# One bias product in four moved from TensorE to an add on GpSimd, in a two-layer graph network kernel

### What is the reference?

```python
h  = relu(layernorm(x))
x1 = x + layer_norm(h + relu([h, agg0] @ upd_W1 + upd_b1) @ upd_W2 + upd_b2) * gamma + beta
h  = relu(layernorm(x1))
h2 = [h, agg1, u]
out = x1 + relu(h2 @ W2a + b2a) @ W2b + b2b       # W2b is 256 x 128, b2b has 128 values
```

### What was edited?

For odd pairs, the second half's output product leaves out the bias product. GpSimd adds `b2b` in place to the second half of that pair's `x1` tile, in its step `p + 3`, behind the `upd_b2` add, once that `x1` has been stored and normalized. VectorE waits for this add before its output sum for that half.

```diff
+        def bias_in_x1(p, half_):
+            return half_ == 1 and p % 2 == 1
...
@@ tensor
                     for half_ in range(2):
-                        biased_rows_product(psD, B2B, [n_v0T[p % 2], n_v1T[p % 2]], W2bs, TILES * half_).then_inc(N["o_ps"], 1)
+                        if bias_in_x1(p, half_):
+                            rows_product(psD, [n_v0T[p % 2], n_v1T[p % 2]], W2bs, TILES * half_, TILES).then_inc(N["o_ps"], 1)
+                        else:
+                            biased_rows_product(psD, B2B, [n_v0T[p % 2], n_v1T[p % 2]], W2bs, TILES * half_).then_inc(N["o_ps"], 1)
@@ vector
                         dve.wait_ge(N["o_ps"], 2 * p + half_ + 1)
+                        if bias_in_x1(p, half_):
+                            dve.wait_ge(N["xb"], (p + 1) // 2)
@@ gpsimd
                     add_row(n_xn[p % 2], upd_b2_b, PAIR_TILES).then_inc(N["hb"], 1)
+                p = s - 3
+                if pair(p) and bias_in_x1(p, 1):
+                    pool.wait_ge(n_x1_stored[p % 4], landed(p, 4))
+                    pool.wait_ge(N["x1n"], p + 1)
+                    add_row(n_x1[p % 4][:, GROUP:PAIR], b2b_b, TILES).then_inc(N["xb"], 1)
```

More of the change, by code:

```diff
@@ L172, in build @@
         S = sems("batch", "stats link var sd norms")
-        N = sems("n", "xn hb hT_ps hT u_ps uT d_ps t z zb x1n h1T_ps h1T v0_ps v1_ps v0T v1T o_ps out")
+        N = sems("n", "xn hb hT_ps hT u_ps uT d_ps t z zb xb x1n h1T_ps h1T v0_ps v1_ps v0T v1T o_ps out")
         n_x_in, n_x1_in, n_x1_stored = (slot_sems(f"n_{w}", 4) for w in ("x_in", "x1_in", "x1_stored"))
```

### Where does the old version spend its time?

How to read it: one execution, slowest core, us unless ns; L and a number is a source line. 1 busy time by engine, 2 the same in 40 slices (tenths; PEclk the granted TensorE clock), 3 DMA queues, 4 the chain that set the end, 5 groups by cost and what they waited for, 6 DMA issues and landing times.

```text
span 2318.6 us, 38028 instructions
## 1 busy us (share of the span) xinstructions
PE 2236.4 (96%) x11187; PEld 1453.8 (63%) x11187; DVE 1946.4 (84%) x7317; ACT 1612.5 (70%) x3093; POOL 1810.9 (78%) x1478
## 2 busy tenths in 40 slices
PE   5899999999999999999999999999989999999997
PEld 3566666666666666666666666666655555555554
DVE  7898899999999999999999999999876677676663
ACT  4787888888888888888888888888863333333332
POOL 6678778877878787887887888888647878888776
PEclk8999999999999999999999999999999999999999
DMA  5565555665665665555565465465454444444441
GB/s 166 130 168 141 164 157 159 170 167 146 181 169 138 175 167 146 169 165 159 158 171 169 142 182 169 139 177 165 114 166 141 132 133 132 137 137 127 134 140 58
DMA packets 185516, 351.17 MB, mean 151 GB/s; under 512 B 37785, under 2 KB 90791, under 8 KB 185310
## 3 DMA queue, kind: packets, MB, share of 16 engines
q1 hardware_dynamic: 131102, 245.61, 32.3%
q0 software_dynamic: 51744, 101.48, 20.4%
q10 hardware_dynamic: 2464, 1.64, 0.2%
HBM read 220.91 MB, written 129.25 MB: 151 GB/s over the span
## 4 chain that ended last, share of the span: by engine, by line
PE 79%; POOL 11%; issue 6%; DVE 2%; DMA 1%; ACT 1%; POOLq 0%; SPq 0%; ACTq 0%; DVEq 0%
PE psD L377 16%; PE psV L355 15%; PE psU L355 15%; PE psT L350 8%; PE psD L368 7%; POOL out L1016 4%; POOL room L1012 4%; PE psD L355 3%; PE psD L374 3%; PE psU L350 2%; PE psV L377 2%; PE psV L516 2%; PE psV L517 2%; PE psU L368 2%; POOL a_room L1012 1%
## 5 line engine op out<-in xcount | busy, mean ns | idle before, releaser
L569 ACT ACTIVATE room<-room,an_shift,an_rstd 128x128 f32<-128x128 f32 x1568 | 623.0, 483 | 8.9 <-DVE an_shift L746 6.3
L727 DVE BATCH_NORM_STATS2 an_stats<-room 128x6 f32<-128x128 f32 x2352 | 481.4, 277 | 6.7 <-DMA room<-x 3.3
L377 PE MATMUL psD<-W2bs,room 128*128 128x128 f32 x3136 | 402.1, 281 | 0.0
L377 PEld LDWEIGHTS psD<-W2bs,room 128*128 128x128 f32 x3136 | 364.8, 191 | 44.4 <-issue 44.4
L1012 POOL DMA_INDIRECT src_row<-row_map_scratch,srcc x196 | 289.4, 1476 | 59.7 <-issue 59.7
L1016 POOL DMA_INDIRECT row_map_scratch<-edge_row,rowidx x196 | 284.0, 1449 | 59.7 <-issue 56.4
L350 PEld LDWEIGHTS psT<-ident,room 128*128 128x128 f32 x1960 | 231.0, 142 | 149.3 <-issue 136.1
L1026 POOL TENSOR_TENSOR room<-room,free_b 128x1024 f32<-128x1024 f32 x98 | 231.9, 2366 | 112.7 <-issue 82.9
L350 PE MATMUL psT<-ident,room 128*128 128x128 f32 x1960 | 257.1, 275 | 22.7 <-ACT room L569 20.8
L559 ACT ACTIVATE room<-psT 128x1024 f32<-128x1024 f32 (+1 forms) x294 | 251.9, 875 | 10.8 <-PE psT L350 10.8
L1016 POOL DMA_INDIRECT out<-room,rowidx x196 | 206.3, 1052 | 58.2 <-issue 52.3
(11 more groups left out here) (127 smaller groups left out, 3927.0 us busy)
## 6 DMA issues: line engine op xcount, KB each, us to landing
room<-x SPq DMA_DIRECT2D x98, 512.0 KB, 4.1
room<-x POOLq DMA_DIRECT2D x98, 512.0 KB, 7.4
x_scratch<-room SPq DMA_DIRECT2D x98, 512.0 KB, 4.3
out<-room SPq DMA_DIRECT2D x98, 512.0 KB, 6.7
a_room<-edge_attr_T SPq DMA_DIRECT2D x49, 256.0 KB, 3.3
a_same<-same_scratch SPq DMA_DIRECT2D x49, 256.0 KB, 3.2
x_scratch<-a_room SPq DMA_DIRECT2D x49, 256.0 KB
room<-x_scratch SPq DMA_DIRECT2D x49, 256.0 KB, 3.6
```

The lines of the kernel that those rows point to most:

```text
L377: last = pe.matmul(tile(ps, j), tile(part, j), weights[:, h, :], start=False, stop=(h == len(parts) - 1 and j == first + TILES - 1))
L569: last = act.activation(tile(dst, j), tile(src, j), func, bias=an.shift[r][:, c:c + 1], scale=an.rstd[r][:, c:c + 1])
L727: last = dve.bn_stats(norms.stats[b % 2][:, first + j, :], tile(src, j))
```

### How fast was the old version?

| what | value |
|---|---|
| median of 3 runs | 2323.06 us (2319.83 to 2323.99) |
| profiled execution, its own time | 2320.45 us |
| profiled execution, span | 2318.6 us |
| mean granted TensorE clock | 0.992 |
| TensorE busy over the span | 2236.4 us (96%) |
| GpSimd busy over the span | 1810.9 us (78%) |
| VectorE, ScalarE busy | 1946.4 us (84%), 1612.5 us (70%) |
| chain that ended last | TensorE 79%, GpSimd 11%, issue 6%, VectorE 2% |
| TensorE busy from 1000 to 1400 us | 395.47 of 400 us, granted clock 1.00 |
| VectorE, ScalarE, GpSimd busy there | 369.49, 332.06, 324.43 us |
| GpSimd busy from 1830 to 2310 us | 382.22 of 480 us |
| L374 products into psD, whole span | 196, of 385 ns each |
| one round (L1026 at 988.46 to L1026 at 1022.69) | 34.23 us |

### What did the forecast say?

The prediction took TensorE's chain of products to bound the node steps, with GpSimd's add hidden and the second stage unchanged. 2323.1 - 15.7 = 2307.4 us, stated as 2308 us, range 2304 to 2316.

### What happened to the run time?

Change in run time: +0.15%.

| | before | after |
|---|---|---|
| median of 22 runs each | 2320.93 us | 2324.36 us |
| ratio after / before, 95% interval | | 1.0015 (1.0009 to 1.0021) |
| profiled execution, its own time | 2320.45 us | 2325.14 us |
| profiled execution, span | 2318.6 us | 2323.3 us |
| TensorE busy | 2236.4 us | 2216.8 us |

The account below looks back on a forecast made before the run.

Parts of the forecast that it names:

- forecast gain of 15.7 us: Steps over the nodes: one bias product gone in each round, 49 in all, at 0.32 us each.
- The chain of waits there runs from product to product: Middle node steps: TensorE, busy 395 of 400 us, bounds them, so each dropped bias product saves its 0.32 us.
- The term of 0.32 us for a product: TensorE's chain: a bias product takes 0.32 us, and the products behind it do not get longer; 49 give 15.7 us.
- GpSimd absorbs the add in the middle: Even steps: GpSimd's 128x512 add of 1.27 us should not reach TensorE, even with a round 0.32 us shorter.
- about 1 us between GpSimd's `upd_b2` add and VectorE's sum: The add's end moves from 1006.01 to 1007.28 us; VectorE takes its result at 1008.33, so about 1 us remains.
- 2.7 us of the gather that shows 3.71: Odd step, GpSimd's last gather: neighbours show 0.94 us, so some 2.7 us is waiting and takes up the shift.
- Start, end and a few disturbed rounds may take a little back: Outside the steady rounds: a small loss, for which the forecast said 2308 us instead of the summed 2307.4.
- The way to the other side: Add 1 us dearer, 0.5 us more GpSimd work slips: TensorE waits 0.5 us a round, 2332 us; slower chance 0.05.
- the band of 0.2%: Whole kernel: time within 0.2% of before, chance 0.09; faster by more had 0.86, slower by more 0.05.

### Why was the prediction wrong?

**The main cause of the measured outcome: the product was taken out of a stretch that ScalarE, too, was setting.** The saving lies in each even step of TensorE. In that step ScalarE works without a gap: it moves `hT` (a transposed pair) out of TensorE's accumulator, normalizes eight `x1` tiles and eight edge tiles, and then moves `uT` (the result of the pair's first update product) out of the accumulator `psU`, which TensorE needs free for its next transposes. In the kernel before, this row of work and TensorE's product into `psU` ended level (about 1004.2 and 1004.19 us). Leaving out the bias product took 0.51 us from TensorE's side and nothing from ScalarE's: TensorE's idle piece in front of those transposes grew from 0.38 to 0.75 us, and the round of two steps fell only from 34.23 to 34.09 us. With the product left out and nothing added, the time was 2318.5 us (before: 2321.9); with the same product left out one step later, where ScalarE has no edge tiles, it was 2303.2 us. Left out in the original place with ScalarE's row 0.8 us shorter, it was 2301.9 us, and the shorter row without the missing product gained nothing (2322.0 against 2321.0).

**The second cause, which turned a small gain into a loss: GpSimd's add costs 7 to 9 us, and all of it at the two ends.** Alone, with all products kept, it took the kernel from 2321.9 to 2331.2 us: its trace was 7.3 us behind by the sixteenth pair of nodes and still 7.3 us at the ninety-second, and the rest came before the second stage. Beside the missing product it cost 6.9 us (3.5 us gained without it, 3.4 us lost with it). With the change confined to the middle pairs the time was 2318.7 us, a gain of 3.2.

From the forecast gain of 15.7 us to the measured loss of 3.4 are 19.1 us: 12.2 are the product, which was worth 3.5, and 6.9 the add.

Point by point:

- *"The chain of waits there runs from product to product" on TensorE, so 49 products of 0.32 us are won whole*: this is the step that failed. The share was right (TensorE busy 395 of 400 us), but once in a round the chain had an idle piece of 0.38 us in front of the `psU` transposes, and what ended it was ScalarE's eviction, behind a row of work with no more than 0.1 us of room. Of the 0.51 us that went from TensorE's work, the round won 0.14.
- *The term of 0.32 us for a product, those behind it no longer than before*: too small. The 16 pieces behind the bias product fell from 1.98 to 1.79 us as well, so that 0.51 us went. By luck this error brought the forecast nearer: with the right size and the same chain it would have been 49 x 0.51 = 25 us of gain.
- *GpSimd absorbs the add in the middle*: right. With the add alone nothing was lost from the sixteenth to the ninety-second pair. In the odd step the forecast kept about 1 us between GpSimd's `upd_b2` add and VectorE's sum, and 0.92 us were measured. The reason given for the other step was partly wrong: 2.7 us of the gather that shows 3.71 were called waiting that would take up the shift, while after the change such a long gather (3.45 us) is still there, in third place instead of fourth. What was really free was the 1.59 us in front of the next add, of which 0.34 was left.
- *"Start, end and a few disturbed rounds may take a little back"*: this was about 1 us in the forecast, a figure with no row behind it; the add's price was read from the middle and carried to the ends. In the first pairs GpSimd already kept VectorE waiting before the change (three waits, 6.3 us in all, up to 330 us); with the add there were five, of 12.2 us. The waits alone do not fix the loss: a kernel without the add had 9.2 us of them and was level with the kernel before at the sixteenth pair. Before the second stage GpSimd now waits for ScalarE's normalization of the last pair to add a row that the last output needs, and only then issues the gathers of the second stage.

The tail in GpSimd's timeline, before:

```profile
1716.92 1.28 POOL L1030 TENSOR_TENSOR a_room<-a_room 128x512 f32<-128x512 f32 x1 [8.22 <-DVE a_room L762]
1721.64 1.05 POOL L1012 DMA_INDIRECT room<-x_scratch,src_row  x1 [3.44 <-issue]
```

and after, where the add at 1727.65 stands ahead of the first gather:

```profile
1716.52 1.27 POOL L1039 TENSOR_TENSOR a_room<-a_room 128x512 f32<-128x512 f32 x1 [7.35 <-DVE a_room L769]
1727.65 1.27 POOL L1035 TENSOR_TENSOR room<-room,free_b 128x512 f32<-128x512 f32 x1 [9.85 <-ACT room L576]
1729.06 1.05 POOL L1021 DMA_INDIRECT room<-x_scratch,src_row  x1
```

The gathers start 7.4 us later, and the first scatter 4.7 us. The gathers do not set the first scatter alone: with the product gone and no add they began 4.1 us earlier than before, and the first scatter only 1.0 us.

- *The way to the other side* (GpSimd's work slips in every second step, TensorE waits 0.5 us a round, 2332 us): not what happened; the middle rounds did not get longer. The time went the other way by the ends, and by 0.15%, inside the band of 0.2% that had been given a chance of 0.09.

What stays open: the granted clock differed between the kernels, and no run isolates its part. From 200 to 270 us it was 0.98 before and 0.93 after, with TensorE busy 65.5 and 62.8 us there; from 1715 to 1765 us it was 1.00 in the profiled execution of before and 0.93 to 0.97 in those of every other kernel. This may be why the product left out alone gave 3.5 us where 7 were expected, and 18.7 us one step later where 25 were expected. The share of the last pair's add is open too: from the ninety-second pair to the first scatter the two kernels with it took 3.2 and 4.4 us longer than the kernel before, but five without it took 0.8 to 2.5 us longer as well.

### What carries over to other kernels?

An engine that is busy 99% of a stretch need not be alone in setting it: before a product is priced, follow the engine that frees its next buffer through the same step and see whether it has a gap there. If it has none, the place of the saving decides; the same 0.5 us a round was worth 3.5 us in one step and 18.7 us in the next. And work put on an engine that has slack in the steady rounds must be priced again at the start, where the rounds are not yet steady, and at the end, where its queue stands ahead of the next stage's first loads: here the add was free in the middle and cost 7 to 9 us at the ends.

### What did the runs show of the hardware?

Most gathers and scatters issued by GpSimd take 0.94 to 1.06 us, but 78 of the 1176 in the kernel before take 2.6 to 7.2 us. Each of them meets VectorE's run of operations with both inputs in SBUF (L754, L762 and the scan L775). Before, GpSimd:

```profile
188.62 7.18 POOL L1016 DMA_INDIRECT row_map_scratch<-edge_row,rowidx  x1 [0.30 <-issue]
196.11 1.00 POOL L1016 DMA_INDIRECT row_map_scratch<-edge_row,rowidx  x1 [0.31 <-issue]
```

and VectorE beside it, without a gap from 188.49 to 196.08 us:

```profile
188.49 2.08 DVE L754 SCALAR_TENSOR_TENSOR room<-room,an_mean,free_b 128x128 f32<-128x128 f32 x8
190.50 2.17 DVE L762 SCALAR_TENSOR_TENSOR room<-room,an_rstd,free_b 128x128 f32<-128x128 f32 x8
192.60 1.27 DVE L775 TENSOR_TENSOR_SCAN a_room<-a_same,a_room 128x512 f32<-128x512 f32 x1
193.79 1.11 DVE L754 SCALAR_TENSOR_TENSOR a_t<-a_t,an_mean,free_b 128x128 f32<-128x128 f32 x4
194.94 1.14 DVE L762 SCALAR_TENSOR_TENSOR a_room<-a_t,an_rstd,free_b 128x128 f32<-128x128 f32 x4
```

The scatter ends at 195.80 us, 0.28 us ahead of VectorE's run and 0.90 us behind the end of VectorE's L754 group on `a_t` (194.90 us). All 78 end in this way, 0.75 to 0.90 us behind the end of one of VectorE's groups, which is a little less than a gather takes alone. They do not wait for the end of the whole run: in the middle rounds the gather of 3.71 us ends at 1021.10 us, 0.75 us behind the scan, with the next group already at work since 1020.27:

```profile
1019.08 1.27 DVE L775 TENSOR_TENSOR_SCAN a_room<-a_same,a_room 128x512 f32<-128x512 f32 x1
1020.27 1.11 DVE L754 SCALAR_TENSOR_TENSOR a_t<-a_t,an_mean,free_b 128x128 f32<-128x128 f32 x4
```

The Trainium skill, page "SBUF — State Buffer", section "Who interferes with whom", says that a VectorE instruction with two SBUF inputs contends with a GpSimd instruction that reads SBUF; its section "Summary: rules for kernel authors" says that of the two the second one to issue blocks fully until the first finishes. The trace agrees as far as it goes (7.18 us against 1.00 for the next scatter), but the scatter sat through four groups of VectorE's instructions and not through one instruction, and no run here took VectorE's operations away: the cause is argued, not shown. If it holds, GpSimd's slack cannot be read from the length of such a gather, because that time was blocked and not free. In the first pairs, where these gathers are longest, VectorE waits 3.33 us, until 202.15 us, for GpSimd's add behind the scatters.

The f32 products behind a bias product in bf16 were 0.19 us longer per half (1.98 against 1.79 us for 16 pieces) than those of a half without it; no run shows why.
